# A fused transformer slice on one core: attention operands transposed for all heads at once, and every fourth pair of probability tiles passed through the DMA transpose as bytes

**Profile.** One profiled execution on the slowest core, in us unless ns is written; L12 is line 12 of the kernel. 1 busy time (PEld: TensorE's weight loads), 2 busy tenths in 40 slices (PEclk: granted clock), 3 DMA queues, 4 the chain that ended last, 5 costly groups with the idle time before them and its releaser, 6 DMA issues.

```text
span 520.4 us, 9233 instructions
## 1 busy us (share of the span) xinstructions
PE 396.0 (76%) x2828; PEld 289.6 (56%) x2828; DVE 398.1 (76%) x570; ACT 332.4 (64%) x557; POOL 202.6 (39%) x313
## 2 busy tenths in 40 slices
PE   1677889797999943776777677877777469989995
PEld 1466779676888842334444444444444459756664
DVE  4799998558863577787889988889888374589995
ACT  3545443641222334598889989889898743599991
POOL 1656651314330032932233333333323510099891
PEclk9988999898999977597789987779877685999999
DMA  8710000000000059299999989989998600234432
GB/s 287 302 48 34 1 1 2 0 0 2 1 0 1 1 145 172 50 174 159 167 174 180 187 164 173 173 162 186 184 170 161 122 1 0 70 138 161 147 138 82
DMA packets 146554, 56.20 MB, mean 108 GB/s; under 512 B 134992, under 2 KB 143056, under 8 KB 145888
## 3 DMA queue, kind: packets, MB, share of 16 engines
q1 hardware_dynamic: 146528, 55.87, 48.7%
HBM read 21.19 MB, written 1.11 MB: 43 GB/s over the span
## 4 chain that ended last, share of the span: by engine, by line
PE 27%; DVE 23%; issue 16%; DMA 15%; ACT 10%; POOL 7%; DVEq 1%; SPq 0%; ACTq 0%; POOLq 0%
DMA pT<-pu 7%; DMA wb<-router_rows 6%; PE psum L1184 5%; DVE smax L1055 5%; ACT pu L739 5%; POOL hp L605 5%; PE psum L1185 5%; PE psum L1186 5%; PE psum L1352 5%; DVE pl L831 4%; DVE prod L871 3%; PE psum L1204 3%; ACT ph L613 2%; DMA toki<-in_tok 2%; PE psum L1315 2%
## 5 line engine op out<-in xcount | busy, mean ns | idle before, releaser
L739 ACT ACTIVATE pu<-psum,smax,qsh 128x1024 uint16<-128x1024 f32 x128 | 153.6, 1206 | 18.2 <-POOL smax L359 10.7
L1055 DVE TENSOR_REDUCE smax<-psum 128x1 f32<-128x1024 f32 x128 | 153.6, 1218 | 14.0 <-PE psum L1352 12.6
L1352 PE MATMUL psum<-kT,qT 128*128 128x512 bf16 x256 | 96.5, 468 | 47.3 <-ACT pu L739 41.4
L1337 PEld LDWEIGHTS psum<-vint,pT 128*128 128x128 f16 x1024 | 53.0, 102 | 55.7 <-issue 19.4
L359 POOL TENSOR_SCALAR smax<-smax,nqsh 128x1 f32<-128x1 f32 x120 | 32.0, 267 | 122.6 <-DVE smax L1055 122.6
L605 POOL TENSOR_TENSOR hp<-hp,wb 128x512 f32<-128x512 f32 x32 | 50.4, 1598 | 40.0 <-DMA wb<-router_rows 39.9
L1337 PE MATMUL psum<-vint,pT 128*128 (+1 forms) x1024 | 54.6, 174 | 9.9 <-DMA pT<-pu 9.8
L831 DVE TENSOR_TENSOR pl<-prod,ph 128x512 fp32r<-128x512 f32 x32 | 40.6, 1268 | 15.1 <-ACT ph L613 15.1
L1352 PEld LDWEIGHTS psum<-kT,qT 128*128 128x128 bf16 x256 | 17.2, 106 | 61.6 <-ACT pu L739 53.1
L613 ACT ACTIVATE ph<-prod 128x512 fp32r<-128x512 f32 x32 | 20.3, 633 | 42.7 <-DVE prod L871 41.9
L871 DVE TENSOR_TENSOR prod<-gate_s,psum 128x512 f32<-128x512 f32 x34 | 23.1, 680 | 25.8 <-PE psum L1186 16.6
(11 more groups left out here) (214 smaller groups left out, 990.9 us busy)
## 6 DMA issues: line engine op xcount, KB each, us to landing
wb<-router_rows SPq DMA_DIRECT2D x16, 512.0 KB, 3.6
cps<-in_cpw SPq DMA_DIRECT2D x3, 1024.0 KB, 12.8
X<-in_x SPq DMA_DIRECT2D x2, 512.0 KB, 4.0
craw<-in_ctx_t SPq DMA_DIRECT2D x1, 1024.0 KB, 7.9
tab<-in_table SPq DMA_DIRECT2D x1, 1024.0 KB, 10.8
side<-in_upper SPq DMA_DIRECT2D x1, 1024.0 KB, 14.9
e1raw<-in_rwg_t SPq DMA_DIRECT2D x2, 512.0 KB, 10.0
e1raw<-in_rw_t SPq DMA_DIRECT2D x2, 512.0 KB, 9.9
```

The costliest lines, as they stand in the source:

```text
L739: act.activation(part(pu, n, t), scores[slot(n, t)], ACT.Exp, bias=smax[t % 4][:, 1:2], scale=qsh[n % 3][:, t:t + 1], accum_out=zsum[n % 3 ...
L1055: dve.reduce_max(smax[t % 4][:, 0:1], scores[slot(n, t)], AX.X).then_inc(S["reduced"], 1)
L1337: mm = pe.matmul(mixed[:, t * HD:(t + 1) * HD], p[:, c * P:(c + 1) * P], vint[:, c, bass.ds(h * HD, HD)], start=c == 0, stop=c == NT - 1)
L1352: mm = pe.matmul(scores[slot(n, t)][:, b * HALF:(b + 1) * HALF], qT[n % 3][:, t * P:(t + 1) * P], kT[n % 3][:, b * HALF:(b + 1) * HALF], s ...
```

**Timings so far.**

| what | value |
|---|---|
| time, median of 3 runs | 523.73 us (520.94 to 524.91) |
| the profiled execution, time | 522.16 us |
| the profiled execution, span | 520.4 us |
| busy in the span: PE, DVE, ACT, POOL | 396.0, 398.1, 332.4, 202.6 us |
| DMA queue q1 | 146528 packets, 55.87 MB, 48.7% of 16 engines' span |

**Reference program.**

```python
q = (x @ Wq + bq).reshape(1, B * N, H, hd)          # B*N = 1024, H = 16, hd = 16
kv = (cond @ Wkv + bkv).reshape(1, -1, 2, H, hd)
k, v = (kv[:, :, 0], kv[:, :, 1])
...
q = _fq_sym(q, axis=-1); k = _fq_sym(k, axis=-1); v = _fq_sym(v, axis=2)   # 127 steps
attn = jnp.einsum('bhqd,bhkd->bhqk', q, k)
attn = jax.nn.softmax(attn.astype(jnp.float32), axis=-1)
attn = _fq_unsigned(attn, axis=-1)                  # rounded to 0..255 per row
out = jnp.einsum('bhqk,bhkd->bhqd', attn, v)
...
return out @ Wp + bp
```

**Patch.** Queries and keys of all 16 heads are laid out in one buffer `wide`, 64 columns for each head (three parts of 16 and 16 zeros). Eight DMA transposes of 128x1024 bf16 turn the keys into `kT` during an earlier stage, and eight more turn the queries into `qT` just ahead of the attention; the head loop reads rows 0 to 47 or 64 to 111 of those. The gathers on GpSimd, the transposes on TensorE and the copies on ScalarE and VectorE of each head are gone, and the loops are written out. `mix` runs ten tiles behind, into two PSUM banks in turn, and `pT` has four buffers.

Of each head's four pairs, pair 2 is written as bytes: the two tiles' values share 16-bit words, one DMA transpose of half the size carries them into `word`, and VectorE writes `word & 255` and `word >> 8` into the two halves of `pT`.

```diff
+SLOT = 64
+STEPS = HEADS * NT
+PAIRS = STEPS // 2
+BYTES = (2,)
+LAG = 10
+UNPACK = 6
...
-        kparts = place("", "kparts", [P, NT, 3, D + HD], BF16)
+        wide = place("", "wide", [P, NT, HEADS, SLOT], BF16)
...
+        kT = place("B", "kT", [P, HEADS // 2, T], BF16)
         at["P"] = at["B"]
         qraw = place("B", "qraw", [P, NT, D], FP32)
-        qint = place("B", "qint", [P, NT, D + HD], BF16)
         qmax = place("B", "qmax", [P, NT, HEADS], FP32)
-        qs = place("B", "qs", [P, NT, HEADS + 1], FP32)
+        qs = place("B", "qs", [P, NT, HEADS], FP32)
         qrs = place("B", "qrs", [P, NT, HEADS], FP32)
-        nqs = place("B", "nqs", [P, NT, HEADS + 1], FP32)
-        xq = place("B", "xq", [P, NT, P], BF16)
-        xk = place("B", "xk", [P, NT, P], BF16)
-        qT = [place("B", f"qT{n}", [P, T], BF16) for n in range(3)]
-        kT = [place("B", f"kT{n}", [P, T], BF16) for n in range(3)]
+        nqs = place("B", "nqs", [P, NT, HEADS], FP32)
...
-        pT = [place("P" if n == 2 else "B", f"pT{n}", [P, 2 * T], BF16) for n in range(3)]
-        assert 2 * 2 * T * 2 <= NT * D * 4
+        pT = [place("H", f"pT{n}", [P, 2 * T], U16) for n in range(4)]
+        qT = place("G", "qT", [P, HEADS // 2, T], BF16)
+        word = [place("G", f"word{n}", [P, T], U16) for n in range(2)]
...
-        operand = bank[6].bitcast(BF16)
-        mixed = bank[7][:, 0:P]
+        mixed = [bank[6][:, 0:P], bank[7][:, 0:P]]
...
+        def slot(g):
+
+            return scores[g % 3]
+
+        def packed(pair):
+
+            return pair % 4 in BYTES
+
+        def packed_before(pair):
+
+            return len(BYTES) * (pair // 4) + sum(b < pair % 4 for b in BYTES)
+
+        def counts(g):
+
+            buffer = pu[g // 2 % 3]
+            if packed(g // 2):
+                return buffer[:, 0:T].bitcast(U8).rearrange("p (k a) -> p a k", a=2)[:, g % 2, :]
+            return half_pair(buffer, g)
+
+        def half_pair(buffer, g):
+
+            return buffer[:, g % 2 * T:(g % 2 + 1) * T]
+
+        def landed(pair):
+
+            return S[f"landed{pair % 3}"], 16 * (pair // 3 + 1)
...
+        def unpack(eng, g):
+
+            pair = g // 2
+            if g % 2 == 0:
+                eng.wait_ge(*landed(pair))
+                if pair >= 4:
+                    eng.wait_ge(S["mix_done"], 2 * (pair - 4) + 2)
+            w, o = word[packed_before(pair) % 2][:, :], half_pair(pT[pair % 4], g)
+            eng.tensor_scalar(o, w, 8 if g % 2 else 255, None,
+                              ALU.logical_shift_right if g % 2 else ALU.bitwise_and).then_inc(S["unpacked"], 1)
...
+            sp.wait_ge(S["kv_plain"], 8)
+            sp.wait_ge(S["k_ready"], 3)
+            for t in range(NT):
+                sp.dma_start_transpose(kT[:, :, t * P:(t + 1) * P],
+                                       wide[:, t, :, :].rearrange("p h w -> p (h w)")).then_inc(S["k_turned"], 16)
...
+            for t in range(NT):
+                sp.wait_ge(S["q_ready"], t // 4 + 1)
+                sp.dma_start_transpose(qT[:, :, t * P:(t + 1) * P],
+                                       wide[:, t, :, :].rearrange("p h w -> p (h w)")).then_inc(S[f"q_turned{t // 4}"], 16)
+
+            for pair in range(PAIRS):
+                sp.wait_ge(S["exped"], 2 * pair + 2)
+                m = pair % 3
+                if packed(pair):
+                    w = packed_before(pair)
+                    if w >= 2:
+                        sp.wait_ge(S["unpacked"], 2 * (w - 2) + 2)
+                    sp.dma_start_transpose(word[w % 2][:, :].rearrange("p (c q) -> p c q", q=P),
+                                           pu[m][:, 0:T]).then_inc(S[f"landed{m}"], 16)
+                else:
+                    if pair >= 4:
+                        sp.wait_ge(S["mix_done"], 2 * (pair - 4) + 2)
+                    sp.dma_start_transpose(pT[pair % 4].bitcast(BF16)[:, :].rearrange("p (c q) -> p c q", q=P),
+                                           pu[m].bitcast(BF16)[:, :]).then_inc(S[f"landed{m}"], 16)
...
-            def queries(h, half_of):
-                t = slice(half_of * NT // 2, (half_of + 1) * NT // 2)
-                pool.tensor_copy(xq[:, t, 0:3 * HD].rearrange("p t (r d) -> p t r d", r=3),
-                                 qint[:, t, bass.ds(h * HD, HD)].unsqueeze(2)
-                                 .broadcast_to((P, NT // 2, 3, HD))).then_inc(S["built"], 1)
-
-            def keys(h, half_of):
-
-                t = slice(half_of * NT // 2, (half_of + 1) * NT // 2)
-                pool.tensor_copy(xk[:, t, 0:3 * HD].rearrange("p t (r d) -> p t r d", r=3),
...
-                                 kparts[:, t, :, bass.ds(h * HD, HD)]).then_inc(S["built"], 1)
...
-            with pool.Fori(0, (HEADS - 1) // 3) as i:
-
-                for n in (1, 2, 3):
-                    head_offsets(3 * i + n, n % 3, 24 * i + 8 * n)
+            for g in range(NT, STEPS):
+                pool.wait_ge(S["reduced"], g + 1)
+                offset(pool, g)
...
+            def head_scalar(h):
                 for t in range(NT):
-                    if t % 2 == 0 and not (begin and t < 6):
-
-                        act.wait_ge(*turned(i, n, t - 6))
-                    act.wait_ge(S["maxed"], g0 + t + 1)
-                    act.activation(part(pu, n, t), scores[slot(n, t)], ACT.Exp, bias=smax[t % 4][:, 1:2],
-                                   scale=qsh[n % 3][:, t:t + 1], accum_out=zsum[n % 3][:, t:t + 1]).then_inc(S["exped"], 1)
-                    if t in (2, 3):
-                        act.wait_ge(S["prepped"], 2 * h + 3)
-                        copy(half(qT[(n + 1) % 3][:, :], int(t > 2)), half(operand, int(t > 2)), "qT_ready")
+                    g = NT * h + t
+                    if t % 2 == 0 and g >= 6:
+
+                        act.wait_ge(*landed(g // 2 - 3))
+                    act.wait_ge(S["maxed"], g + 1)
+                    act.activation(counts(g), slot(g), ACT.Exp, bias=smax[g % 4][:, 1:2],
+                                   scale=qs[:, t, h:h + 1], accum_out=zsum[h % 3][:, t:t + 1]).then_inc(S["exped"], 1)
...
+            for h in range(HEADS):
+                head_scalar(h)
...
-            def key_turn(h, n):
-
-                dve.wait_ge(S["prepped"], 2 * h + 2)
-                dve.tensor_copy(kT[n][:, :], operand).then_inc(S["kT_ready"], 1)
...
+            dve.wait_ge(S["k_turned"], 16 * NT)
+            for a in range(2):
+
+                u = slice(a * NT // 2, (a + 1) * NT // 2)
+                own.link(dve.tensor_tensor(qg[:, u, :, :], qg[:, u, :, :],
+                                           qrs[:, u, :].unsqueeze(3).broadcast_to((P, NT // 2, HEADS, HD)), ALU.mult))
+                first, others = (wide[:, u, :, c].rearrange("p t h d -> p (t h) d")
+                                 for c in (slice(0, HD), slice(HD, 3 * HD)))
+                own.link(dve.tensor_scalar(first, qg[:, u, :, :].rearrange("p t h d -> p (t h) d"), MAGIC, -MAGIC,
+                                           ALU.add, ALU.add))
+                dve.tensor_copy(others.rearrange("p g (r d) -> p g r d", r=2),
+                                first.unsqueeze(2).broadcast_to((P, NT // 2 * HEADS, 2, HD))).then_inc(S["q_ready"], 1)
...
+            def head_ends(g):
+
+                h, t = g // NT - 1, g % NT
+                if h >= 0 and t == 3:
+                    head_inverse(h)
+                if h >= 0 and t == 5:
+                    head_scale(h)
+                if (g - LAG - 1) % NT == NT - 1 and g - LAG - 1 > 0:
+                    head_output((g - LAG - 1) // NT)
+
+            for g in range(STEPS):
+                dve.wait_ge(S["scored"], g + 1)
+                if g >= 4:
+
+                    dve.wait_ge(S["exped"], g - 3)
+                dve.reduce_max(smax[g % 4][:, 0:1], slot(g), AX.X).then_inc(S["reduced"], 1)
+                if g < NT:
+
+                    dve.wait_ge(S["reduced"], g + 1)
+                    offset(dve, g)
+                if packed((g - UNPACK) // 2) and g >= UNPACK:
+                    unpack(dve, g - UNPACK)
+                head_ends(g)
...
-            def prepare(x):
-
-                for t in range(NT):
-                    mm = pe.transpose(operand[:, t * P:(t + 1) * P], x[:, t, :], idb[:, :])
-                mm.then_inc(S["prepped"], 1)
...
+            def mix(g):
+
+                pair, h, t = g // 2, g // NT, g % NT
+                if packed(pair):
+                    pe.wait_ge(S["unpacked"], 2 * packed_before(pair) + g % 2 + 1)
+                else:
+                    pe.wait_ge(*landed(pair))
+                if t == 0 and h >= 2:
+
+                    pe.wait_ge(S["head_out"], h - 1)
+                p = half_pair(pT[pair % 4], g).bitcast(FP16)
                 for c in range(NT):
-                    mm = pe.matmul(mixed[:, t * HD:(t + 1) * HD], p[:, c * P:(c + 1) * P],
```

(178 more changed lines are left out.)

76 lines of the change are left out of this document (9 added, 67 removed).

**After the run.** Faster: a run takes 1.1% less time than it did.

The changed kernel takes 516.89 us (median of 4 runs, 516.47 to 519.96) against 523.75 us before (520.94 to 524.91): ratio 0.9892, 95% interval 0.985 to 0.9935, so 1.1% faster, between 5 and 7 us.

The account below looks back on a forecast made before the run. Three near-equal limits (DMA, VectorE, the score-to-exp chain) bound the head loop, with VectorE becoming the limit. 9 us gained less 3 and 1 lost gave about 5 to 6 us gained: 518 us, range 508 to 530 us.

Parts of the forecast that it names:

- 9 us gained in the head loop: Head loop, first exp to end of last: 1.46 us a tile, 0.07 less, or 9 us over 128 tiles.
- 3 us lost at its start: Before the first score: four DMA transposes, 5.6 us plus some 2 us latency, replace 5 us of preparation; 3 us lost.
- 1 us lost earlier: Ahead of the attention: strided writes of the keys' parts may cost 1 us.
- VectorE as the new limit: Head loop: VectorE stays near 1.41 to 1.46 us a tile and becomes the limit, with DMA at about 1.23.
- The bit operation's estimate: Head loop, VectorE: two added 16-bit operations on 1024 columns, 0.35 to 0.65 us each.
- the smaller transposes: Head loop: an eighth fewer bytes in the transposes; DMA falls from 1.41 to about 1.23 us a tile.
- the copying of each head's operands: Head loop: ScalarE loses two query copies a head, 0.60 us each; VectorE loses the keys' copy, 0.68 us a head.
- The rival named with the forecast: Head loop: bit operations take 1.22 us each, 13 us over 16 heads; kernel 540 us; slower by over 1%: 0.19.

**Why the prediction was right on the time, and which of its terms were off.**

The forecast was 518 us, from 9 us gained in the head loop, 3 us lost at its start and 1 us lost earlier; measured were 516.89 us, from 523.75 us. The direction and the main trade, a shorter loop against a later start, were right. That the total came within about 1 us is in part luck: in the profiled executions the loop gave 4.7 us more than forecast and the stages around it took 7.9 us more, and by those two executions alone the gain is 2.2 us.

**The loop gained more, 13.7 us (195.6 to 181.9 us).** The loop is the stretch from the first exp to the end of the last, 128 tiles. The forecast took VectorE as the new limit at 1.46 us a tile; the tiles take 1.42 us. The bit operation's estimate, 0.35 to 0.65 us, held: 0.417 us. But no engine sets the pace: VectorE is busy 0.93 of the loop, and 10.2 us more of work on it lengthen the loop by only 3.5 us. In the chain of work that ended last from 215 to 403 us, ScalarE's exps hold 31.5%, VectorE's maxima 24.2% and the transposes of the probabilities 16.1%.

**The bytes are not what made the loop shorter.** The forecast named the smaller transposes, an eighth of the bytes, first among its reasons. With all pairs passing as 16-bit words the loop took 180.1 us, and the kernel 513.39 us. The transposes then followed at 1.41 us a tile (the DMA share was 1.04), no slower than the 1.42 us of the loop with the bytes.

**The main cause of the gain, as far as the runs show it, is the copying of each head's operands that left ScalarE and VectorE.** Before, ScalarE copied queries for 17.9 us inside the loop and VectorE keys for 10.9 us. Put back alone, as bare time that nobody waits for, ScalarE's copies lengthen the loop by 3.9 us and VectorE's copy by 3.5 us: 7.4 of the 13.7 us, if the two add up. In a variant with a single PSUM bank for the mix the two together cost less, 4.4 us of the kernel's time. The forecast had this reason too, but behind the bytes.

**The other 6 us stay open.** Several things left or changed at once: the 16 transposes of each head on TensorE, ScalarE's waits for them (6.9 us), VectorE's waits for the last mix of a head (14.2 us, gone with the lag of ten and not with the preparation), the second PSUM bank, the fourth buffer of `pT` and the loops, now written out. With transposes, copies and their waits put back in the variant with a single bank, the time rose from 542.11 us with the bare copies to 566.03 us. This shows that the transposes and the waits on them can cost much, but not which of the two does, and that variant isn't the loop before: its 23.9 us can't be set against the remaining 6 us.

**The start lost more, 5.2 us instead of 3.** The transposes were sized right: 7.6 us forecast in place of 5 us of preparation, and 7.6 us measured from the finished first half of the queries to the first scores (218.96 us), in place of 4.8 us. VectorE's work ahead of them took the other 2.4 us. What the forecast missed is that GpSimd, rid of its gathers, starts its bias addition (4.54 us) and subtractions ten microseconds earlier, beside VectorE's preparation of the queries. With GpSimd held back until the queries were written, that stage shrank by 3.1 us.

**The 1 us lost earlier was 3.5 us in the profiled execution, for another reason.** The keys' writes at a stride cost nothing, 1.22 us each as before. The memset of the padding (1.80 us on GpSimd) runs beside a layer norm: VectorE's four normalisations took 2.90 us instead of 1.37, and TensorE, which waited for them, then ran at a granted clock of 0.66 from 100 to 110 us instead of 0.84. The memset wasn't moved alone; this is read from the trace. In the traces of nine variants with the same code up to there the delay was 1.2 to 2.8 us, so part of the 3.5 us is chance.

**The tail was left out of the sum, 3.2 us.** The last bytes are taken apart while GpSimd subtracts for 9.64 us: 2.15 and 2.36 us instead of 0.42 us each, then 2.09 us instead of 0.17 us for 8 columns. The tail is the time from the last exp to ScalarE's first read of the transposed output. With GpSimd held back both at the start and until the last output, the tail took 6.6 us instead of 9.9 us, and the kernel 512.12 us instead of 516.89 us.

The Trainium skill ("SBUF — State Buffer", section "Who interferes with whom") says that VectorE's `tensor_scalar` and copies in their two-port modes share a port pair with GpSimd, which one of them holds for its whole instruction while the other blocks. The trace agrees: 1.93 us beside GpSimd's addition against 0.23 us with GpSimd held back; and a `tensor_reduce` of VectorE, a kind that by that section never contends on this chip, took its usual 0.69 us beside the same addition (at 202.72 us).

The rival named with the forecast, bit operations as slow as a maximum and 540 us, didn't come: they take a third of its time.

**What to carry to other kernels.**

When a change takes work off GpSimd, look at what GpSimd does next and which operations of VectorE it then runs beside: here three such meetings (1.5, 3.1 and 3.3 us) cost over half of the 13.7 us gained, and one wait on GpSimd before each of the last two gave 4 to 5 us back. Before paying an engine to shrink a transfer, run the kernel without that part: here the transfers could just follow at full size, and the version without the bytes was no slower (513.39 us, its loop 180.1 against 181.9 us). To find what work cost that several engines hand to each other in a loop, put back its busy time alone, engine by engine, in the kernel as it is: a variant that changes the order as well (here the single bank, 20.8 us slower by itself) answers another question.

**What the runs showed of the hardware.**

- The granted clock of TensorE was 0.83 in 220 to 400 us before and 0.50 throughout after, though its matmuls were busy 0.91 of the stretch (each score matmul 617 ns on average, 468 before). Scores over 128 rows instead of 48 (two heads mixed, for the time alone) brought it to 0.58, 16 transposes a head with 48-row scores left it at 0.50. The loop became shorter all the same.
- ScalarE writes `uint8` at a stride of two bytes as fast as `uint16` (1202 and 1204 ns for 1024 columns from PSUM).
- In the loop of 180.1 us, 64 DMA transposes of 128x2048 16-bit elements passed, one every 2.81 us at a DMA share of 1.04; eight of 128x1024 in a row were issued every 1.33 us and landed after 3.3 us.
- VectorE's `tensor_scalar` ended with GpSimd's operation beside it: 8 columns took 2.09 us instead of 0.17 us.
